# A graph layer on 100,000 nodes: one bias add moves from GpSimd to VectorE, and the roots of the variances come behind the norms

## What was changed

VectorE adds b2 to both even blocks of a batch, nine steps behind the statistics as for the third block before; GpSimd's add, its semaphore and the wait on it are gone. The count that the output add waits for is changed to match. On ScalarE the roots (`deviations`) are issued behind the four norms (`normalise`) of their step, and not ahead of them.

```diff
-        def b2_by_pool(i, c):
-            return c % BATCH == 0 and not in_tail(i, c)
-
         def b2_by_dve(i, c):
-            return c % BATCH == 2 or in_tail(i, c)
+            return c % 2 == 0 or in_tail(i, c)
...
             if in_tail(i, c):
-                return i * U + c + 1 - (N_BLOCKS - B2_TAIL) * (BATCH - 1) // BATCH
-            return i * UB + c // BATCH + 1
+                return i * U + c + 1 - (N_BLOCKS - B2_TAIL) // 2
+            return i * (U // 2) + c // 2 + 1
...
-            def add_b2(i, c):
-                pool.wait_ge(h_ready, no(i, c) + 1)
-                pool.sem_inc(pairs_seen, 1)
-                nc.gpsimd.tensor_tensor(x_t[:, c, :, :], x_t[:, c, :, :],
-                                        b2_sb[:, 0, :].unsqueeze(1).broadcast_to([128, TILES, D]), ALU.add).then_inc(xb_by_pool, 1)
-
...
-                if (c - B2_POOL_LAG) % BATCH == 0 and not (isinstance(i, int) and i * U + c - B2_POOL_LAG >= N_BLOCKS - B2_TAIL):
-                    run(add_b2, i, c, B2_POOL_LAG)
...
-                if b2_by_pool(i, c):
-                    dve.wait_ge(xb_by_pool, i * UB + c // BATCH + 1)
-                elif b2_by_dve(i, c):
+                if b2_by_dve(i, c):
                     dve.wait_ge(xb_ready, dve_b2_count(i, c))
...
                 run(copy_h, i, c, COPY_LAG)
+                if not is_early(i, c - NORM_LAG):
+                    run(normalise, i, c, NORM_LAG)
                 if c % BATCH == BATCH - 1:
                     run(deviations, i, c)
-                if not is_early(i, c - NORM_LAG):
-                    run(normalise, i, c, NORM_LAG)
                 run(bias_relu, i, c, RELU_LAG)
```

More of the change, by code:

```diff
@@ L65 @@
 B2_LAG = 9
-B2_POOL_LAG = 8
 GATHER_LEAD = 3
@@ L237, in gnn_layer @@
         xb_ready = sem("xb_ready")
-        xb_by_pool = sem("xb_by_pool")
         o_ready = sem("o_ready")
@@ L607, in in_any_order @@
                         in_offset=None, bounds_check=NODES - 1, oob_is_err=False).then_inc(g_agg, 16)
-            pool.wait_ge(s_prm, 64)
             with pool.If(ordinary(pool) == 0):
-                pipeline(pool, step, B2_POOL_LAG)
+                pipeline(pool, step, Z_LAG)
             with pool.Else():
```

## The program it belongs to

```python
h = jnp.maximum(_layernorm(x, axis=-1), 0.0)
msg = jax.nn.relu(h[src] + edge_attr)
agg = jax.ops.segment_sum(msg, dst, num_segments=x.shape[0])
u = jax.nn.relu(((1.0 + eps) * h + agg) @ W1 + b1)
return x + u @ W2 + b2
```

## Baseline

| what | before |
|---|---|
| median of 3 runs | 625.41 us (624.95 to 625.82) |
| the profiled execution | 624.51 us, span 622.8 us |
| TensorE busy | 569.7 us (91%) |
| ScalarE busy | 569.2 us (91%) |
| VectorE busy | 534.8 us (86%) |
| GpSimd busy | 393.4 us (63%) |
| GpSimd adding b2 (line 571) | 46 adds, 60.2 us, 1308 ns each |
| DMA | 260 GB/s over the span |

### Profiler output for the unedited kernel

The page is one execution under the profiler, slowest core; times in us unless marked ns, Lnnn a source line. Parts: engine busy times, 40 slices in busy tenths (PEclk is TensorE's granted clock), DMA queues, the critical chain, the costliest instruction groups (busy, mean ns, idle before and its releaser), DMA issues.

```text
span 622.8 us, 15742 instructions
## 1 busy us (share of the span) xinstructions
PE 569.7 (91%) x3631; PEld 456.1 (73%) x3631; DVE 534.8 (86%) x1377; ACT 569.2 (91%) x1332; POOL 393.4 (63%) x617
## 2 busy tenths in 40 slices
PE   1008999999999999999999999999999999999997
PEld 0006787788787787887887887877887878878886
DVE  4847999899999899899899899898898898998874
ACT  1575599999999999999999999999999999999993
POOL 7669867757666766766686776766766677632100
PEclk9999999999999999999999999999999999999999
DMA  8467789988989989988888989989889889886424
GB/s 258 141 190 225 234 278 284 298 273 280 292 285 292 301 264 289 295 271 295 282 259 296 301 265 291 292 269 294 285 266 306 284 270 306 262 250 207 128 102 158
DMA packets 123885, 162.22 MB, mean 260 GB/s; under 512 B 19987, under 2 KB 58128, under 8 KB 123852
## 3 DMA queue, kind: packets, MB, share of 16 engines
q10 hardware_dynamic: 53122, 99.67, 48.3%
q1 hardware_dynamic: 64458, 49.32, 26.1%
q0 software_dynamic: 6272, 12.86, 6.9%
HBM read 97.39 MB, written 64.40 MB: 260 GB/s over the span
## 4 chain that ended last, share of the span: by engine, by line
PE 64%; DVE 13%; issue 6%; ACT 6%; POOL 4%; ACTq 3%; DMA 2%; DVEq 0%; SPq 0%; POOLq 0%
PE ps_u L1101 22%; PE ps_o L1111 21%; PE ps_h L1094 10%; PE ps_h L1086 8%; DVE sel L805 4%; DVE stats L634 3%; PE ps_o L1107 2%; ACT hT L976 2%; DVE m_lo L795 2%; ACT m_hi L971 2%; POOL xs_t L508 2%; ACTq L943 1%; ACTq L366 1%; POOL z_t L525 1%; ACT h_t L963 1%
## 5 line engine op out<-in xcount | busy, mean ns | idle before, releaser
L963 ACT ACTIVATE h_t<-x_t,nbias,rstd 128x128 f32<-128x128 f32 x784 | 321.6, 490 | 3.0 <-DVE nbias L784 2.4
L1111 PEld LDWEIGHTS ps_o<-w_sb,uT 128*128 128x128 f32 x1568 | 205.4, 191 | 81.8 <-issue 71.3
L508 POOL DMA_INDIRECT xs_t<-in_x,ind_t x196 | 198.8, 1014 | 41.6 <-issue 37.4
L1101 PE MATMUL ps_u<-hT,w_sb 128*128 128x512 f32 x392 | 207.2, 610 | 5.9 <-ACT hT L976 4.0
L1111 PE MATMUL ps_o<-w_sb,uT 128*128 128x128 f32 x1568 | 206.3, 275 | 0.0
L825 DVE TENSOR_TENSOR o_t<-ps_o,x_t 128x512 f32<-128x512 f32 x196 | 133.5, 681 | 60.9 <-PE ps_o L1111 58.0
L1086 PE MATMUL ps_h<-ident,h_t 128*128 128x128 f32 x784 | 118.6, 274 | 34.6 <-issue 34.6
L634 DVE BATCH_NORM_STATS2 stats<-x_t 128x6 f32<-128x256 f32 x392 | 146.8, 416 | 0.0
L981 ACT ACTIVATE uT<-ps_u,b_sb 128x512 f32<-128x512 f32 x196 | 133.0, 679 | 2.9 <-PE ps_u L1101 2.9
L1094 PE MATMUL ps_h<-sel,m_hi 128*128 128x344 f32 (+1 forms) x392 | 125.4, 334 | 0.3 <-DVE m_lo L795 0.3
L976 ACT ACTIVATE hT<-ps_h 128x512 f32<-128x512 f32 x196 | 115.6, 590 | 5.0 <-PE ps_h L1094 4.7
(11 more groups left out here) (83 smaller groups left out, 252.0 us busy)
## 6 DMA issues: line engine op xcount, KB each, us to landing
out<-o_t ACTq DMA_DIRECT2D x97, 512.0 KB
x_t<-in_x ACTq DMA_DIRECT2D x91, 512.0 KB, 5.5
v_t<-msgs SPq DMA_DIRECT2D x294, 66.0 KB
msgs<-z_t SPq DMA_DIRECT2D x48, 264.0 KB
ea_t<-in_edge_attr SPq DMA_DIRECT2D x48, 256.0 KB, 5.4
xs_t<-in_x,ind_t POOLq DMA_INDIRECT x196, 3.5
x_t<-in_x SPq DMA_DIRECT2D x6, 512.0 KB, 10.1
ind_t<-in_indices SPq DMA_DIRECT2D x43, 4.0 KB, 5.2
```

The costliest lines, as they stand in the source:

```text
L508: pool.indirect_dma_start(out=xs_t[:, slot, j, :], out_offset=None, in_=x, in_offset=bass.IndirectOffsetOnAxis(ap=ind_t[:, slot, 0, j:j + ...
L963: last = sc.activation(h_t[:, c % H_SLOTS, j, :], x_t[:, c, j, :], ACT.Relu, bias=nbias[:, k, o + j:o + j + 1], scale=rstd[:, k, o + j:o + ...
L1101: te.matmul(ps_u[c % 2][:], w1_sb[:], hT[:, c % 4, :], start=True, stop=True).then_inc(psu_ready, 1)
L1111: last = te.matmul(ps[:, 128 * j:128 * j + 128], uT[:, c % 4, 128 * j:128 * j + 128], w2_sb[:], start=(j == 0 and not b2_by_pe(i, c)), sto ...
```

## Measured

Change in run time: -1.6%.

The kernel after the change took 614.52 us (614.33 to 616.53) against 625.18 us: the ratio is 0.9836, with a 95% interval from 0.9814 to 0.9858, so 10.7 us or 1.6% faster. The profiled execution has a span of 612.9 us (622.8 us before).

A forecast was written before the change was run, and what follows sets the result against it. The prediction took ScalarE and TensorE, both nearly full, to bound the kernel at 2.90 us per block. Of the root's 4.5 us, 1.7 us came off 625.41 us, with nothing for the adds: 623.7 us, range 619.5 to 628.5 us.

The forecast's parts named there:

- The direction and the place: Steady stretch: bias adds hidden on VectorE; the root behind four norms loses its wait on full ScalarE; 1.7 us off 625.41 us.
- the root's idle time as the whole price of its wait, 4.5 us: ScalarE ahead of the root: 3.8 us idle in 41 batches, taken as 49/41 x 3.8 = 4.5 us over the run.
- TensorE, nearly full as well, should keep more than half of it.: At the end of the run: TensorE keeps more than half of the root's 4.5 us from showing, leaving 1.7 us.
- Its top tenth in every slice: TensorE, 100 to 570 us: the table's top tenth in ScalarE's full slices; these two allow one block in 2.90 us.
- nothing counted for GpSimd: GpSimd loses 60.2 us of adds; busy 63%, its adds end well before anything waits for them, so no gain counted.
- VectorE took the adds into its wait for TensorE: VectorE, 150 us of the steady stretch: 8.8 us of added adds fit into 14.7 us idle, so hidden, about 96% busy.
- The feared delay: VectorE at 96% falls behind 0.1 us per batch, scales reach ScalarE late; 46 delays make 630 us; slower overall given 0.26.

## Looking back

### Why the prediction came out too small

**The direction and the place were right.** It was forecast that the root behind the norms would lose its wait for the statistics, and that this acts on a full engine. That is the main cause of the measured 10.7 us: with the roots alone moved, the kernel took 617.33 us against 625.13 us, 7.8 us less. With the whole change, but ScalarE's wait for the statistics put back ahead of the norms, it took 625.28 us, and nothing was left of the gain. With one norm of four ahead of the root it took 615.26 us, and nearly all of the gain was kept. So it is the wait that cost: ScalarE reached it right behind the copy of the transposed block, hT, before the statistics were there.

**The step that failed first: the root's idle time as the whole price of its wait, 4.5 us.** The prediction took 3.8 us of idle time in 41 batches, 0.09 us each, and scaled it to 49. But the idle column begins only when the last record has ended, and ScalarE's next instruction starts before that: behind hT, whose record takes 0.59 us, after 0.48 us when it needn't wait. The first 0.11 us of a wait are thus not counted as idle. With the root behind hT, 0.68 us passed from start to start (the mean of 39 batches): 0.20 us more per batch, and not 0.09 us, so 8.4 us in 42 batches. Measured between the 25th and the 193rd output add, which are 42 batches: 486.63 us before and 478.71 us after, 7.9 us less. The Trainium skill, in "ScalarE: Activation LUTs", under "What ACT_TABLE_LOAD costs", says that back-to-back activations overlap by about 93 ns; the 0.11 us here is near that.

**The second: "TensorE, nearly full as well, should keep more than half of it."** TensorE kept none of it back that can be seen, for ScalarE alone accounts for the pace, before and after. From start to start, when it needn't wait, ScalarE takes 0.385 us for a norm, 0.478 us for the copy hT, 0.570 us for uT (bias and ReLU behind the first product), 0.414 us for m_hi (made from the messages) and 0.212 us for the root, the same before and after. A batch has 16, 4, 4, 2 and 1 of them, together 11.39 us, which is 2.85 us per block; after the change 478.71/168 = 2.85 us passed per block. The wait's 0.20 us per batch on top make 2.90 us, and before the change 486.63/168 = 2.90 us passed. TensorE's work, at the shortest distances between its starts, is 0.355 + 0.587 + 0.856 + 0.890 us per block and 0.215 us for the bias product in every second block, together 2.80 us, so by this estimate it still has some room. Its top tenth in every slice was read as a limit close by. But the profile models the ends of matmuls, and a matmul that waits can be drawn as busy: from 250 to 400 us before the change TensorE's records leave 0.8 us of idle time, where 0.10 us in each of 52 blocks would be 5 us.

**The third: nothing counted for GpSimd.** In the steady stretch that is right: with the bias move alone, the 168 blocks took 486.51 us against 486.63 us. But GpSimd has hardly any slack while the pipeline fills. Its first three adds, at 52, 61 and 71 us and of 1.27 us each, stood ahead of gathers that later work waits for: without the first of them, the next gather started at 52.57 us in place of 53.81 us. The move alone gave 1.5 us (623.62 us), on top of the moved roots 2.8 us (617.33 to 614.52 us), and three of the 46 adds, those of blocks 0, 4 and 8, bring most of that (615.37 us). A busy share of 63% over the span said nothing of this stretch.

**Right:** VectorE took the adds into its wait for TensorE, which fell from 14.7 to 6.0 us in 150 us, and to 8.4 us with the bias move alone. The feared delay, scales that come late from a VectorE near its limit, did not come: ScalarE's norms had no idle time ahead of them in 470 us. In one batch near 340 us the root, which started 0.94 us behind its statistics, still ended 1.4 us before the reciprocal that uses it.

**Left open:** the roots alone (7.8 us) and the bias move alone (1.5 us) add up to 9.3 us of 10.7 us; whether the rest is an interplay in the fill or scatter of the runs isn't told apart. How much a ScalarE with less work would still gain was not tried; TensorE's 2.80 us per block is near.

### What to carry to other kernels

On an engine that is full and works in its program's order, put an instruction whose operand arrives just in time behind work that is ready: here even one activation of 0.4 us ahead of it hid the wait. Price such a wait by the distance of starts, not by the idle column; add up those distances per block to see which engine sets the pace. Read who has slack from the stretch in question: an engine with spare time on average can be the limit while a pipeline fills. When an edit repeats waits in a loop, look at the instruction loads before its time is taken as an answer.

### What had not been expected of the hardware

**Records grow on an engine that never runs dry.** In the kernel after, the record of one and the same copy by ScalarE takes 0.62 us at 100 us, 0.97 us at 300 us and 1.11 us at 500 us:

```profile
100.23 0.62 ACT L960 ACTIVATE hT<-ps_h 128x512 f32<-128x512 f32 x1
...
299.84 0.97 ACT L960 ACTIVATE hT<-ps_h 128x512 f32<-128x512 f32 x1
...
499.42 1.11 ACT L960 ACTIVATE hT<-ps_h 128x512 f32<-128x512 f32 x1
```

Before, where each batch had a wait, it stayed at 0.58 to 0.60 us at those times. The starts are no farther apart, and the kernel is faster; so a mean that doubles is here no slower instruction. Why the records grow, no run here shows.

**A longer loop of one engine can stop at its turn.** When ScalarE's loop repeated its waits and their register arithmetic in every step, the engine stood still for 2.4 to 2.8 us in each pass of 24 blocks, instruction loads in their queue rose from 0.17 to 0.39 MB, and the kernel took 631.68 us; with the same order of work without the repeated waits it took 614.35 us. The Trainium skill, in "Runtime: NRT & Kernel Launch", under "Instruction fetch mechanics", says that a taken branch to code outside what the engine holds forces a load of that code before the engine goes on; the pauses at the turn and the added loads agree with that.
